# Seven block products in another order: 7 ahead of 5 in an attention block on one core

## The chip, the cores and the metric

The kernel runs on one core of a Trainium2 chip. The time is that of one execution on the device in microseconds (us), as the median of several runs. The engines are named as in the profile: PE is TensorE (matrix products into PSUM banks), PEld its weight loads, DVE is VectorE, ACT is ScalarE, POOL is GpSimd, SP is SyncE with its DMA queue. Each engine works through its own list of instructions in order; semaphores tie the lists together.

## The reference

Sixteen images of 512 channels by 32x32 pixels go through a group norm (32 groups) and one attention head over the 1024 pixels, and a residual is added:

```python
hn = _group_norm(x, gamma, beta)
qkv = jnp.einsum('bchw,oc->bohw', hn, qkv_w) + qkv_b[None, :, None, None]
q, k, v = jnp.split(qkv, 3, axis=1)          # each to (b, 1024, 512)
attn = jax.nn.softmax(jnp.einsum('bnc,bmc->bnm', q, k) * scale, axis=-1)
out = jnp.einsum('bnm,bmc->bnc', attn, v)
out = jnp.einsum('bchw,oc->bohw', out, proj_w) + proj_b[None, :, None, None]
return x + out
```

## The kernel before

The weights are folded first: q and k weights into one 512x512 matrix, v and projection weights into another. Then come sixteen images, and the kernel calls an image a batch. Each has four stages on PE. Stage t multiplies the image by the first folded matrix (2 rows of tiles, r = 0, 1), stage u multiplies it by the second (4 pairs of tiles, j = 0 to 3), stage s forms the scores (4 pairs, j = 0 to 3), and stage o multiplies the softmax by the result of u (8 tiles). Each number is held as two fp16 halves, so a product of blocks is three matmuls (lines L962, L963, L964 in the helper `three`) for each of two steps in depth: six matmuls.

Stages t, u and s use seven block products in place of eight, and additions on DVE and ACT. I call a row of t, or a pair of u or s, a *group*; a group is seven products into five banks (t, u) or six (s). `ORDER` is the order of the seven on PE. Product 2 accumulates into the bank of product 1 after ACT has copied that (in t and u); product 3 accumulates into the bank of product 5 after DVE has read that. The six or five readings on DVE are called steps here, k0 to k4 (t, u) or k0 to k5 (s):

- k0 adds product 6 to the copy of product 1 (L646 in t, L694 in u, L709 in s).
- k1 adds product 7 to the result of k0 (L649, L694, L712).
- k2 adds product 5 to the result of k1 (L655, L694, L703). PE's product 3 waits for k2.
- The rest read products 4 and 3 (and 2 in s) from their banks (L659 and L661, L694, L703). The last step reads the bank of product 5 again, which by then holds 5 and 3 together.

There are seven working banks. `USES` lists their uses in order, with the semaphore value that frees each; use n waits for use n - 7 (`free`). Between these steps DVE's list has other work: in stage t and u `t_low` (L668, the low halves of the result of t), in stage s `inverse` (L737, L739: the softmax sums, which wait for ACT's exponentials at L453), `p_low` (L743: low halves of the softmax), `row_max` (L726, L730, L733) and parts of the next image's norm. DVE's list in stage u is k0, k1, k2 of a pair, then for pairs 1 and 2 one `t_low`, then k3 and k4. POOL runs `u_low` (L319) in stage u, two for each pair, and k2 of pairs 2 and 3 waits for both of the pair two before (semaphore `u_lo`).

Stage s, for one pair on DVE, in this order:

```python
s_part(b, j, 0)
...
if j > 0:
    inverse(b, j - 1)
s_part(b, j, 1)
s_part(b, j, 2)
if j > 0:
    p_low(b, j - 1, 0)
```

Of the kernel before, what the change touches and what calls it, by code (L numbers as in the profile page):

```python
# [7 lines left out]
def attention_block_kernel(nc, x, gamma, beta, qkv_w, qkv_b, proj_w, proj_b, out):  # L8
# [28 lines left out]

    LEFT = {1: 0, 2: 1, 3: 6, 4: 2, 5: 3, 6: 4, 7: 5}
    RIGHT = {1: 0, 2: 1, 3: 2, 4: 6, 5: 3, 6: 4, 7: 5}
    ORDER = (1, 6, 5, 7, 2, 4, 3)  # L40
    NP = len(ORDER)
    TR, UJ, SJ = 2, MT // 2, MT // 2
    PER = {"t_act": 2 * TR, "t_dve": 5 * TR, "u_act": 2 * UJ, "u_dve": 5 * UJ,
# [2 lines left out]

    USES = []
    for r in range(TR):
        USES += [("t", r, 1, "t_act", 2 * r + 2), ("t", r, 6, "t_dve", 5 * r + 1), ("t", r, 5, "t_dve", 5 * r + 5),
                 ("t", r, 7, "t_dve", 5 * r + 2), ("t", r, 4, "t_dve", 5 * r + 4)]  # L50
    for j in range(UJ):
        USES += [("u", j, 1, "u_act", 2 * j + 2), ("u", j, 6, "u_dve", 5 * j + 1), ("u", j, 5, "u_dve", 5 * j + 5),
                 ("u", j, 7, "u_dve", 5 * j + 2), ("u", j, 4, "u_dve", 5 * j + 4)]
    for j in range(SJ):
        USES += [("s", j, 1, "s_act", j + 1), ("s", j, 6, "s_dve", 6 * j + 1), ("s", j, 5, "s_dve", 6 * j + 6),
                 ("s", j, 7, "s_dve", 6 * j + 2), ("s", j, 2, "s_dve", 6 * j + 4), ("s", j, 4, "s_dve", 6 * j + 5)]
    for i in range(2 * CT):
        USES += [("o", i, 0, "out", i + 1)]
    MB = 7
# [7 lines left out]
    with ctx:  # L67
# [79 lines left out]
        def srow(j, h):  # L147
            a = 3 + 4 * (j % 2) + 2 * h
            return tmp[:, a:a + 2, :].rearrange("p a n -> p (a n)")

        def eu(j):
            return mid[:, 2048 * (j % 2):2048 * (j % 2) + 3 * BW].rearrange("p (a n) -> p a n", n=BW)

        def uf(j):
            a = 2048 * (j % 2) + 3 * BW
            return mid[:, a:a + 4 * BW].rearrange("p (a b n) -> p a b n", a=2, n=BW)
# [47 lines left out]
        def wait(eng, s, per, batch, off):  # L204

            reg, c = batch
            if reg is None:
                if per * c + off > 0:
                    eng.wait_ge(s, per * c + off)
            else:  # L210
                assert per * (c + 1) + off > 0
                eng.wait_ge(s, reg * per + (per * c + off))
# [352 lines left out]
        def _(dve):  # L565
# [9 lines left out]
            def bk(kind, i, p):  # L575
                return bank[AT[kind, i, p] % MB]
# [60 lines left out]
                v.tensor_tensor(xl[:, p, s, :], f[:, s, :], xh[:, p, s, :], ALU.subtract).then_inc(xlo_done, 1)  # L637

            def t_part(b, r, k):
                pe_at = NP * r + (2, 4, 4, 6, 7)[k]  # L640
                wait(dve, full["t"], NP * TR, b, pe_at)
                own = lambda n: wait(dve, ev["t_dve"], PER["t_dve"], b, 5 * r + n)
                if k == 0:
                    own(0)
                    wait(dve, ev["t_act"], PER["t_act"], b, 2 * r + 1)
                    ins = v.tensor_tensor(et[:, 1, :], bk("t", r, 6)[:, :], et[:, 0, :], ALU.add)  # L646
                elif k == 1:
                    own(1)
                    ins = v.scalar_tensor_tensor(out=et[:, 2, :], in0=bk("t", r, 7)[:, :], scalar=ta[:, 2 + r:3 + r],  # L649
                                                 in1=et[:, 1, :], op0=ALU.add, op1=ALU.add)  # L650
                elif k == 2:
                    own(2)
                    if r > 0:
                        wait(dve, t_sum, 4 * TR, b, 4 * r - 3)
                    ins = v.tensor_tensor(tf[:, 2, :], bk("t", r, 5)[:, :], et[:, 2, :], ALU.add)  # L655
                elif k == 3:
                    if r > 0:
                        wait(dve, t_sum, 4 * TR, b, 4 * r)
                    ins = v.tensor_tensor(tf[:, 1, :], et[:, 2, :], bk("t", r, 4)[:, :], ALU.subtract)  # L659
                else:  # L660
                    ins = v.scalar_tensor_tensor(out=tf[:, 7, :], in0=bk("t", r, 5)[:, :], scalar=ta[:, r:r + 1],  # L661
                                                 in1=et[:, 1, :], op0=ALU.add, op1=ALU.add)
                ins.then_inc(ev["t_dve"], 1)
# [7 lines left out]
                                       op0=ALU.mult, op1=ALU.subtract).then_inc(t_lo, 1)  # L671

            def u_part(b, j, k):
                pe_at = NP * j + (2, 4, 4, 6, 7)[k]
                wait(dve, full["u"], NP * UJ, b, pe_at)
                own = lambda n: wait(dve, ev["u_dve"], PER["u_dve"], b, 5 * j + n)
                e, f = eu(j), uf(j)
                if k == 0:
                    own(0)
                    wait(dve, ev["u_act"], PER["u_act"], b, 2 * j + 1)  # L680
                    src, s, base, dst = bk("u", j, 6), US, e[:, 0, :], e[:, 1, :]
                elif k == 1:
                    own(1)
                    src, s, base, dst = bk("u", j, 7), US, e[:, 1, :], e[:, 2, :]
                elif k == 2:
                    own(2)
                    if j >= 2:
                        wait(dve, u_lo, 2 * UJ, b, 2 * (j - 2) + 2)
                    src, s, base, dst = bk("u", j, 5), US, e[:, 2, :], f[:, 1, 1, :]
                elif k == 3:  # L690
                    src, s, base, dst = bk("u", j, 4), -US, e[:, 2, :], f[:, 0, 1, :]
                else:
                    src, s, base, dst = bk("u", j, 5), US, e[:, 1, :], f[:, 1, 0, :]
                v.scalar_tensor_tensor(out=dst, in0=src[:, 0:BW], scalar=s, in1=base,  # L694
                                       op0=ALU.mult, op1=ALU.add).then_inc(ev["u_dve"], 1)

            def s_part(b, j, k):
                pe_at = NP * j + (2, 4, 4, 5, 6, 7)[k]
                wait(dve, full["s"], NP * SJ, b, pe_at)
                own = lambda n: wait(dve, ev["s_dve"], PER["s_dve"], b, 6 * j + n)  # L700

                def part(dst, a, c, op, h, m):
                    return v.tensor_tensor_reduce(out=dst, in0=a, in1=c, scale=1.0, scalar=-3.0e38, op0=op, op1=ALU.max,  # L703
                                                  accum_out=mx[:, j, h, m:m + 1])

                if k == 0:
                    own(0)
                    wait(dve, ev["s_act"], PER["s_act"], b, j + 1)
                    ins = v.tensor_tensor(et[:, 1, :], bk("s", j, 6)[:, :], et[:, 0, :], ALU.add)  # L709
                elif k == 1:  # L710
                    own(1)
                    ins = v.tensor_tensor(et[:, 2, :], bk("s", j, 7)[:, :], et[:, 1, :], ALU.add)  # L712
                elif k == 2:
                    own(2)
                    ins = part(srow(j, 1)[:, H:N], bk("s", j, 5)[:, :], et[:, 2, :], ALU.add, 1, 1)
                elif k == 3:
                    ins = part(srow(j, 0)[:, 0:H], bk("s", j, 2)[:, :], et[:, 0, :], ALU.add, 0, 0)
                elif k == 4:
                    ins = part(srow(j, 1)[:, 0:H], et[:, 2, :], bk("s", j, 4)[:, :], ALU.subtract, 1, 0)
                else:  # L720
                    ins = part(srow(j, 0)[:, H:N], bk("s", j, 5)[:, :], et[:, 1, :], ALU.add, 0, 1)
                ins.then_inc(ev["s_dve"], 1)
# [167 lines left out]
            def one(b, last):  # L890
                bn = nxt(b)
                first = b[1] == 0
                for k in range(3):
                    t_part(b, 0, k)
# [60 lines left out]
        def _(pe):  # L955
# [24 lines left out]
            def t_row(b, r):  # L980
                w = slice(r * P, r * P + P)
                for p in ORDER:
                    if p == 7 and r == 0 and b[1] == 0:
                        pe.wait_ge(bt_read, CT)
                    if p == 2:
                        wait(pe, ev["t_act"], PER["t_act"], b, 2 * r + 1)
                        dst = bank[AT["t", r, 1] % MB]
                    elif p == 3:
                        wait(pe, ev["t_dve"], PER["t_dve"], b, 5 * r + 3)
                        dst = bank[AT["t", r, 5] % MB]  # L990
                    else:
                        dst = free(b, ("t", r, p))
                    i, j = LEFT[p], RIGHT[p]
                    three(dst[:, :], lambda k: ((ah[:, k, i, w], al[:, k, i, w]), (xh[:, k, j, :], xl[:, k, j, :])), 2,
                          p not in (2, 3), p not in (1, 5)).then_inc(full["t"], 1)

            def u_pair(b, m):
                w = slice(m * P, m * P + P)
                for p in ORDER:
                    if p == 2:  # L1000
# [11 lines left out]
            def s_pair(b, m):  # L1012
                w = slice(m * P, m * P + P)
                for p in ORDER:
                    if p == 3:
# [116 lines left out]
```

## Time and profile before

| what | value |
|---|---|
| median of 3 runs | 1926.43 us (1926.04 to 1926.51) |
| the profiled execution, its own time | 1927.71 us |
| its span in the trace | 1926.0 us |
| granted clock of PE over the span, share of full speed | 0.994 |
| PE busy | 1887.9 us, 98% of the span |
| DVE, ACT, POOL busy | 66%, 47%, 32% of the span |
| one image in the middle of the run | 116.0 us |

The profiled execution is 1.7 us longer than its span: that lies ahead of the first and behind the last instruction. A time in a row is in us from the start of the span. A matmul in a row has a modelled end, 0.27 us (257 columns) or 0.38 us (512 columns) after its start, while the next one starts 0.11 or 0.215 us after it; so a pause of PE is best read from starts.

### The profile page before, as it was taken

What the parts mean: (1) busy time and instruction counts of PE and PEld (TensorE: products, weight loads), DVE (VectorE), ACT (ScalarE), POOL (GpSimd) and SP (SyncE); (2) the same over time, 40 slices, a digit from 0 to 9 for tenths busy, and PEclk for the clock granted to TensorE, in tenths of its full rate; (3) what the DMA queues carried; (4) which work ended last, traced back from release to release, by engine and by line L of the source; (5) the groups of instructions that cost most, each with busy time, mean ns of one, the idle gap of its engine ahead of it and who ended that gap; (6) DMA issues with size and microseconds to landing.
All of it is one profiled execution on the core that took longest, in us unless ns stands there. A gap on an engine that the chain in (4) does not pass through costs nothing.

```text
span 1926.0 us, 25675 instructions
## 1 busy us (share of the span) xinstructions
PE 1887.9 (98%) x9987; PEld 981.6 (51%) x9987; DVE 1267.1 (66%) x2402; ACT 896.8 (47%) x1178; POOL 612.3 (32%) x399
## 2 busy tenths in 40 slices
PE   8799999999999999999999999999999999999999
PEld 4444646446464554646446464554645446464454
DVE  7875666667667575676667657575676666667563
ACT  4444453535446254553535546254553535545251
POOL 1403434143342323433143342323433043341320
PEclk9899999999999999999999999999999999999999
DMA  4035061451605326061351715326062351615224
GB/s 175 23 61 158 15 155 51 72 148 31 161 28 117 103 49 170 6 157 57 66 153 23 164 34 101 118 44 167 9 151 69 66 153 23 163 35 86 90 45 109
DMA packets 350842, 173.67 MB, mean 90 GB/s; under 512 B 274920, under 2 KB 340480, under 8 KB 350720
## 3 DMA queue, kind: packets, MB, share of 16 engines
q1 hardware_dynamic: 350672, 172.02, 36.7%
q8 instruction: 78, 1.28, 0.3%
q14 instruction: 44, 0.36, 0.1%
q10 hardware_dynamic: 48, 0.01, 0.0%
HBM read 71.32 MB, written 33.55 MB: 54 GB/s over the span
## 4 chain that ended last, share of the span: by engine, by line
PE 84%; DVE 11%; issue 2%; ACT 1%; DMA 0%; SPq 0%; POOL 0%; DVEq 0%; ACTq 0%
PE bank L962 28%; PE bank L964 28%; PE bank L963 28%; DVE tmp L703 2%; DVE mid L743 2%; DVE mid L694 1%; DVE tmp L712 1%; ACT tmp L453 1%; DVE tmp L709 1%; DMA xs<-in_x 0%; DVE xl L637 0%; DVE st L585 0%; DVE al L841 0%; DVE bl L879 0%; DVE rinv L737 0%
## 5 line engine op out<-in xcount | busy, mean ns | idle before, releaser
L963 PE MATMUL bank<-ptl,uu 128*128 128x512 f16 x1024 | 388.1, 379 | 0.0
L964 PE MATMUL bank<-pth,uu 128*128 128x512 f16 x1024 | 388.1, 379 | 0.0
L962 PE MATMUL bank<-pth,uu 128*128 128x512 f16 x1024 | 388.1, 379 | 0.0
L962 PE MATMUL bank<-xh,top 128*128 128x512 f16 x896 | 340.6, 380 | 3.6 <-DVE mx L703 2.5
L964 PE MATMUL bank<-xh,top 128*128 128x512 f16 x896 | 340.3, 380 | 0.0
L963 PE MATMUL bank<-xl,top 128*128 128x512 f16 x896 | 340.1, 380 | 0.0
L325 POOL TENSOR_TENSOR top<-top 128x512 f32<-128x512 f32 x30 | 60.9, 2029 | 642.2 <-ACT top L384 642.2
L962 PE MATMUL bank<-bh,xh 128*128 128x257 f16 x896 | 246.0, 275 | 16.2 <-DVE mid L694 11.0
L964 PE MATMUL bank<-bh,xl 128*128 128x257 f16 x896 | 245.3, 274 | 0.0
L963 PE MATMUL bank<-bl,xh 128*128 128x257 f16 x896 | 245.1, 274 | 0.0
L743 DVE SCALAR_TENSOR_TENSOR mid<-tmp,rsc,mid 128x1024 f16<-128x1024 f32 x128 | 179.0, 1408 | 45.6 <-ACT mid L464 45.6
L453 ACT ACTIVATE tmp<-tmp,nbias,esc 128x1024 f32<-128x1024 f32 x128 | 157.9, 1235 | 96.8 <-DVE nbias L733 96.8
L637 DVE TENSOR_TENSOR xl<-top,xh 128x1536 f16<-128x1536 f32 (+1 forms) x64 | 141.5, 2215 | 83.8 <-ACT xh L394 77.0
L309 POOL TENSOR_TENSOR tmp<-tmp 128x512 f32<-128x512 f32 x32 | 40.5, 1266 | 474.9 <-DVE tmp L661 390.1
L319 POOL TENSOR_TENSOR uu<-mid,uu 128x512 f16<-128x512 f32 x128 | 164.2, 1304 | 58.2 <-ACT uu L435 57.4
L962 PE MATMUL bank<-xh,ah 128*128 128x512 f16 x448 | 170.8, 381 | 9.0 <-DVE xl L637 7.6
L694 DVE SCALAR_TENSOR_TENSOR mid<-bank,mid 128x257 f32<-128x257 f32 x320 | 129.9, 422 | 69.1 <-PE bank L964 56.9
L963 PE MATMUL bank<-xl,ah 128*128 128x512 f16 x448 | 170.6, 381 | 0.0
L964 PE MATMUL bank<-xh,al 128*128 128x512 f16 x448 | 170.5, 381 | 0.0
L668 DVE SCALAR_TENSOR_TENSOR top<-tmp,top 128x1536 f16<-128x1536 f32 x64 | 160.6, 2509 | 4.7 <-ACT top L413 4.7
L962 PEld LDWEIGHTS bank<-pth,uu 128*128 128x128 f16 x1024 | 100.3, 98 | 120.7
L964 PEld LDWEIGHTS bank<-pth,uu 128*128 128x128 f16 x1024 | 100.2, 98 | 120.8
(158 smaller groups left out, 2705.7 us busy)
## 6 DMA issues: line engine op xcount, KB each, us to landing
ob<-in_x SPq DMA_DIRECT2D x128, 256.0 KB, 3.5
out<-ob SPq DMA_DIRECT2D x128, 256.0 KB, 3.2
xs<-in_x SPq DMA_DIRECT2D x15, 2048.0 KB, 9.0
pth<-in_L_conv_qkv_w SPq DMA_DIRECT2D x8, 256.0 KB, 4.5
xs<-in_x SPq DMA_DIRECT2D x4, 512.0 KB, 7.7
pth<-mid SPq DMA_TRANSPOSE x128, 3.3
ptl<-mid SPq DMA_TRANSPOSE x128, 3.3
ptl<-in_L_conv_proj_w SPq DMA_DIRECT2D x1, 1024.0 KB, 10.5
```

What stands on the lines that cost most here:

```text
L309: g.tensor_tensor(tf[:, 3, :], tf[:, 7, :], tf[:, 2, :], ALU.add).then_inc(t_sum, 1)
L319: g.tensor_tensor(ul[:, j + UJ * h, :].rearrange("p (i n) -> p i n", i=2), uf(j)[:, h, :, 0:CH], uh[:, j + UJ * h, :].rearrange("p (i n) - ...
L325: g.tensor_tensor(f[:, 5, :], f[:, 2, :], f[:, 3, :], ALU.subtract).then_inc(x_sum, 1)
L453: a.activation(srow(j, h), srow(j, h), ACT.Exp, bias=nbias[:, j, h:h + 1], scale=esc[:, 0:1], accum_out=ssum[:, j, h:h + 1]).then_inc(exp_ ...
L637: v.tensor_tensor(xl[:, p, s, :], f[:, s, :], xh[:, p, s, :], ALU.subtract).then_inc(xlo_done, 1)
L668: v.scalar_tensor_tensor(out=tl[:, r, s, :].rearrange("p s n -> p (s n)"), in0=tf[:, s, :].rearrange("p s n -> p (s n)"), scalar=FT, in1=t ...
L694: v.scalar_tensor_tensor(out=dst, in0=src[:, 0:BW], scalar=s, in1=base, op0=ALU.mult, op1=ALU.add).then_inc(ev["u_dve"], 1)
L703: return v.tensor_tensor_reduce(out=dst, in0=a, in1=c, scale=1.0, scalar=-3.0e38, op0=op, op1=ALU.max, accum_out=mx[:, j, h, m:m + 1])
L743: v.scalar_tensor_tensor(out=phl(j, h, 1), in0=srow(j, h), scalar=rsc[:, j, h:h + 1], in1=phl(j, h, 0), op0=ALU.mult, op1=ALU.subtract).th ...
L962: mm(dst, wh, mh, start=(start and k == 0), stop=False, skip_group_check=True)
L963: mm(dst, wh, ml, start=False, stop=False, skip_group_check=True)
L964: ins = mm(dst, wl, mh, start=False, stop=(stop and k == n - 1), skip_group_check=True)
```

## The change

Product 7 goes ahead of product 5. `USES` is reordered to match, so 7 takes the third bank of a group and 5 the fourth. DVE keeps its order of steps; k1 now waits for three products of its group in place of four. In the first row of the first image the wait for `bt_read` moves from product 7 to product 5, that is, it stays ahead of the fourth product.

```diff
-    ORDER = (1, 6, 5, 7, 2, 4, 3)
+    ORDER = (1, 6, 7, 5, 2, 4, 3)
...
     for j in range(UJ):
-        USES += [("u", j, 1, "u_act", 2 * j + 2), ("u", j, 6, "u_dve", 5 * j + 1), ("u", j, 5, "u_dve", 5 * j + 5),
-                 ("u", j, 7, "u_dve", 5 * j + 2), ("u", j, 4, "u_dve", 5 * j + 4)]
+        USES += [("u", j, 1, "u_act", 2 * j + 2), ("u", j, 6, "u_dve", 5 * j + 1), ("u", j, 7, "u_dve", 5 * j + 2),
+                 ("u", j, 5, "u_dve", 5 * j + 5), ("u", j, 4, "u_dve", 5 * j + 4)]
...
             def t_part(b, r, k):
-                pe_at = NP * r + (2, 4, 4, 6, 7)[k]
+                pe_at = NP * r + (2, 3, 4, 6, 7)[k]
...
             def u_part(b, j, k):
-                pe_at = NP * j + (2, 4, 4, 6, 7)[k]
+                pe_at = NP * j + (2, 3, 4, 6, 7)[k]
...
             def s_part(b, j, k):
-                pe_at = NP * j + (2, 4, 4, 5, 6, 7)[k]
+                pe_at = NP * j + (2, 3, 4, 5, 6, 7)[k]
...
             def t_row(b, r):
                 w = slice(r * P, r * P + P)
                 for p in ORDER:
-                    if p == 7 and r == 0 and b[1] == 0:
+                    if p == 5 and r == 0 and b[1] == 0:
                         pe.wait_ge(bt_read, CT)
```

The same exchange is made in the lines of `USES` for t and s.

Here is DVE's list in stage u of an image, from k0 of pair 2 over the `t_low` behind it (L668) to the first steps of pair 3, with the banks that it reads and the semaphores that it waits for. Before:

```order
L694 SCALAR_TENSOR_TENSOR mid<-bank0,mid 128x257 [waits u_act_evac,u_dve_evac,u_full]
L694 SCALAR_TENSOR_TENSOR mid<-bank2,mid 128x257 [waits u_dve_evac,u_full]
L694 SCALAR_TENSOR_TENSOR mid<-bank1,mid 128x257 [waits u_lo,u_dve_evac,u_full]
L668 SCALAR_TENSOR_TENSOR top<-tmp,top 128x2048 [waits t_hi]
L694 SCALAR_TENSOR_TENSOR mid<-bank3,mid 128x257 [waits u_full]
L694 SCALAR_TENSOR_TENSOR mid<-bank1,mid 128x257 [waits u_full]
```

And in the change:

```order
L694 SCALAR_TENSOR_TENSOR mid<-bank0,mid 128x257 [waits u_act_evac,u_dve_evac,u_full]
L694 SCALAR_TENSOR_TENSOR mid<-bank1,mid 128x257 [waits u_dve_evac,u_full]
L694 SCALAR_TENSOR_TENSOR mid<-bank2,mid 128x257 [waits u_lo,u_dve_evac,u_full]
L668 SCALAR_TENSOR_TENSOR top<-tmp,top 128x2048 [waits t_hi]
L694 SCALAR_TENSOR_TENSOR mid<-bank3,mid 128x257 [waits u_full]
L694 SCALAR_TENSOR_TENSOR mid<-bank2,mid 128x257 [waits u_full]
```

No instruction changes its place on DVE; k1 reads the bank of PE's third product (now 7) and k2 and k4 the bank of its fourth (now 5).

Here is PE's list at the end of a pair of stage s, product 3 of the pair (`top` and `xh` are the operands of s), as a piece of the difference:

```order
 L963 MATMUL bank0<-xl,top 128x512
 L964 MATMUL bank0<-xh,top 128x512
-L962 MATMUL bank4<-xh,top 128x512
-L963 MATMUL bank4<-xl,top 128x512
-L964 MATMUL bank4<-xh,top 128x512
+L962 MATMUL bank5<-xh,top 128x512
+L963 MATMUL bank5<-xl,top 128x512
+L964 MATMUL bank5<-xh,top 128x512
```

Product 3 is still the seventh, and accumulates into the bank of product 5, which is now one further on.

## Rows read from the trace of the kernel before

**Rows 1.** The page: the span and PE's busy time.

```profile
span 1926.0 us, 25675 instructions
...
PE 1887.9 (98%) x9987; PEld 981.6 (51%) x9987; DVE 1267.1 (66%) x2402; ACT 896.8 (47%) x1178; POOL 612.3 (32%) x399
```

**Rows 2.** Waits of PE, whole span: us in total, times, longest.

```profile
PE bank L962 <- DVE mid L694: 11.0, 30, 0.8
...
PE bank L962 <- DVE mx L703: 2.5, 2, 2.2
```

**Rows 3.** Windows: one image; busy us of each engine, PE's clock, DMA.

```profile
348.00:464.00 116.00, 115.21 (x617) 59.90 (x616) 76.79 (x145) 55.01 (x73) 38.62 (x24) 1.00 0.38 91
```

**Rows 4.** PE's timeline about four starts of product 3: start, duration.

```profile
321.44 0.28 PE L962 MATMUL bank<-bh,xh 128*128 128x257 f16 x1 [0.48 <-DVE mid L694]
...
335.10 0.27 PE L963 MATMUL bank<-bl,xh 128*128 128x257 f16 x1
335.20 0.27 PE L964 MATMUL bank<-bh,xl 128*128 128x257 f16 x1
335.71 0.28 PE L962 MATMUL bank<-bh,xh 128*128 128x257 f16 x1 [0.23 <-DVE mid L694]
...
361.99 0.38 PE L963 MATMUL bank<-xl,top 128*128 128x512 f16 x1
362.20 0.38 PE L964 MATMUL bank<-xh,top 128*128 128x512 f16 x1
362.49 0.39 PE L962 MATMUL bank<-xh,top 128*128 128x512 f16 x1
...
371.35 0.38 PE L964 MATMUL bank<-xh,top 128*128 128x512 f16 x1
371.81 0.39 PE L962 MATMUL bank<-xh,top 128*128 128x512 f16 x1
```

**Rows 5.** DVE's timeline in stage u, pairs 1 to 3.

```profile
324.95 0.43 DVE L694 SCALAR_TENSOR_TENSOR mid<-bank,mid 128x257 f32<-128x257 f32 x1 [0.89 <-PE bank L964]
325.48 0.43 DVE L694 SCALAR_TENSOR_TENSOR mid<-bank,mid 128x257 f32<-128x257 f32 x1
325.82 2.10 DVE L668 SCALAR_TENSOR_TENSOR top<-tmp,top 128x1536 f16<-128x1536 f32 x1
...
328.69 0.43 DVE L694 SCALAR_TENSOR_TENSOR mid<-bank,mid 128x257 f32<-128x257 f32 x1
329.57 0.42 DVE L694 SCALAR_TENSOR_TENSOR mid<-bank,mid 128x257 f32<-128x257 f32 x1 [0.46 <-PE bank L964]
330.09 0.43 DVE L694 SCALAR_TENSOR_TENSOR mid<-bank,mid 128x257 f32<-128x257 f32 x1
330.43 2.99 DVE L668 SCALAR_TENSOR_TENSOR top<-tmp,top 128x2048 f16<-128x2048 f32 x1
...
335.23 0.42 DVE L694 SCALAR_TENSOR_TENSOR mid<-bank,mid 128x257 f32<-128x257 f32 x1
```

**Rows 6.** POOL's timeline over the same stretch.

```profile
325.18 1.13 POOL L319 TENSOR_TENSOR uu<-mid,uu 128x512 f16<-128x512 f32 x1
...
326.26 2.65 POOL L319 TENSOR_TENSOR uu<-mid,uu 128x512 f16<-128x512 f32 x1
...
329.07 1.13 POOL L319 TENSOR_TENSOR uu<-mid,uu 128x512 f16<-128x512 f32 x1 [0.15 <-ACT uu L435]
...
330.15 1.13 POOL L319 TENSOR_TENSOR uu<-mid,uu 128x512 f16<-128x512 f32 x1
```

**Rows 7.** DVE's timeline, the fifth image: `t_low` of 1536 elements.

```profile
674.48 1.75 DVE L668 SCALAR_TENSOR_TENSOR top<-tmp,top 128x1536 f16<-128x1536 f32 x1
```

**Rows 8.** DVE's timeline in stage s, pair 1.

```profile
350.22 0.17 DVE L739 TENSOR_SCALAR rsc<-rinv 128x2 f32<-128x2 f32 x1
350.83 0.69 DVE L712 TENSOR_TENSOR tmp<-bank,tmp 128x512 f32<-128x512 f32 x1 [0.44 <-PE bank L964]
```

**Rows 9.** ACT's timeline: the exponentials of pair 1.

```profile
357.27 1.25 ACT L453 ACTIVATE tmp<-tmp,nbias,esc 128x1024 f32<-128x1024 f32 x1 [0.53 <-DVE nbias L733]
```

More of the change, by code:

```diff
@@ L48, in attention_block_kernel @@
     for r in range(TR):
-        USES += [("t", r, 1, "t_act", 2 * r + 2), ("t", r, 6, "t_dve", 5 * r + 1), ("t", r, 5, "t_dve", 5 * r + 5),
-                 ("t", r, 7, "t_dve", 5 * r + 2), ("t", r, 4, "t_dve", 5 * r + 4)]
+        USES += [("t", r, 1, "t_act", 2 * r + 2), ("t", r, 6, "t_dve", 5 * r + 1), ("t", r, 7, "t_dve", 5 * r + 2),
+                 ("t", r, 5, "t_dve", 5 * r + 5), ("t", r, 4, "t_dve", 5 * r + 4)]
     for j in range(UJ):
-        USES += [("u", j, 1, "u_act", 2 * j + 2), ("u", j, 6, "u_dve", 5 * j + 1), ("u", j, 5, "u_dve", 5 * j + 5),
-                 ("u", j, 7, "u_dve", 5 * j + 2), ("u", j, 4, "u_dve", 5 * j + 4)]
+        USES += [("u", j, 1, "u_act", 2 * j + 2), ("u", j, 6, "u_dve", 5 * j + 1), ("u", j, 7, "u_dve", 5 * j + 2),
+                 ("u", j, 5, "u_dve", 5 * j + 5), ("u", j, 4, "u_dve", 5 * j + 4)]
     for j in range(SJ):
-        USES += [("s", j, 1, "s_act", j + 1), ("s", j, 6, "s_dve", 6 * j + 1), ("s", j, 5, "s_dve", 6 * j + 6),
-                 ("s", j, 7, "s_dve", 6 * j + 2), ("s", j, 2, "s_dve", 6 * j + 4), ("s", j, 4, "s_dve", 6 * j + 5)]
+        USES += [("s", j, 1, "s_act", j + 1), ("s", j, 6, "s_dve", 6 * j + 1), ("s", j, 7, "s_dve", 6 * j + 2),
+                 ("s", j, 5, "s_dve", 6 * j + 6), ("s", j, 2, "s_dve", 6 * j + 4), ("s", j, 4, "s_dve", 6 * j + 5)]
     for i in range(2 * CT):
```

## The prediction, on record before the changed kernel was run

> **What bounds the kernel now.** I began with the page: PE is busy for 1887.9 of 1926.0 us [rows 1], so no other engine can set the time except through PE's pauses. The windows by image say how large these are in steady work: an image takes 116.0 us, PE is busy for 115.21 of them at full clock [rows 3]. Between matmuls that nothing holds back, starts lie 0.11 us (u) or 0.215 us (t, s, o) apart [rows 4], and the change alters neither their number nor their shapes. So the change can win only pauses, and lose only by making new ones.
>
> Where they are: the waits put 11.0 us in 30 times on k steps of stage u [rows 2]. This list misses pauses shorter than the modelled tail of a matmul, so I went through PE's starts over the whole trace. An image has four pauses, all ahead of product 3, which waits for k2:
>
> - u, pair 0: the seventh product starts at 321.44 after 0.48 us of visible wait; with the 0.16 by which the modelled end of the matmul before overhangs the next start (0.27 - 0.11), 0.64 us by starts.
> - u, pair 3: 335.20 to 335.71 is 0.51 against 0.11, a pause of 0.40.
> - s, pair 2: 362.20 to 362.49 is 0.29 against 0.215, a pause of 0.075.
> - s, pair 3: 371.35 to 371.81 is 0.46 against 0.215, a pause of 0.245 [rows 4].
>
> The pattern repeats almost to the hundredth. The two of u come in 15 images each (the 30 waits; 15 x (0.48 + 0.23) is 10.7 of the 11.0 us), the two of s in 14 (not in the first image and not in the last). Together 1.36 us an image is all that this change could touch in steady work; the larger stalls of the first image are behind weight preparation and the first norm.
>
> **What the change does, step by step.** Nothing is added or removed: as many matmuls, weight loads, DVE steps and DMAs. The one thing moved is when k1 may start: after the third product of a group, that is 0.66 us (six times 0.11) earlier in u, 1.29 us in t and s. k2 needs 5, which ends fourth as before, and can start then if k1 is through. Where DVE waited for PE at k1, k2 and all that is queued behind it come earlier by at most one step: 0.53 us in u (324.95 to 325.48 [rows 5]), about 0.8 in t and s, where a step reads 512 columns and not 257. Banks: the last bank to be freed (that of 5) now stands one place later in its group, so its next user comes one product later; the bank of 7 is freed at k1 and is used one product earlier, with over a microsecond to spare in each group I checked. No new wait there.
>
> *Stage t* gains nothing. k1 and k2 come earlier, but k3 and k4 wait for products 4 and 3 themselves, and `t_low`, POOL's sums and the next stage hang on k4.
>
> *u, pair 0* keeps its pause. DVE comes to k0 late, out of a `t_low` that itself hangs on product 3 of t, when all products that k0 to k2 need are already there.
>
> *u, pair 3.* Here the late instruction is k2 at 335.23 [rows 5], the fifth DVE instruction behind the `t_low` of 2048 elements at 330.43, which takes 2.99 us; none of those between waits for PE in the timeline. So the question is whether that `t_low` ends earlier. In pair 1, k2 could start at 324.95 in place of 325.48, and `t_low` at 325.29 in place of 325.82. But POOL's first L319 has begun at 325.18 [rows 6] and the `t_low` seems to work only once it has ended: 325.18 + 1.13 is 326.31, and 327.92, where `t_low` ends, is 1.61 later. Undisturbed it takes 1.75 [rows 7]. The second L319, from 326.26, takes 2.65 in place of 1.13 and ends 0.99 us after `t_low`. The two engines exclude each other in these operations. So this `t_low` still ends at 327.92, and k0 of pair 2 stays at 328.69. Now k1: before, it waited until 329.57 for the fourth product; the third is there 0.66 sooner, at 328.91, so it starts at 328.69 + 0.53 = 329.22, k2 at 329.75, and the second `t_low` at 329.75 + 0.34 = 330.09. POOL's two L319 start at 329.07 and 330.15 [rows 6]. Before, `t_low` came at 330.43, after the second of them, and finished 2.14 us after that one's end (331.28). Now it comes 0.06 us ahead of the second. If it is let in when the first ends, at 330.20, it ends at about 332.35 in place of 333.42, k2 of pair 3 is then bound by product 5, seven products after 329.57, at 334.2, and ends near 334.6, and product 3 starts without a pause. That saves 0.40 us an image, 15 x 0.40 = 6.0 us. If POOL goes first, `t_low` ends at 333.42 as before and this term is nothing. I take the first: at 325.82 against 326.26 DVE was let in ahead of the later POOL instruction, and there is no row in which the later starter won.
>
> The Trainium skill's page "SBUF — State Buffer", section "SBUF: two separate sides", says that of a DVE operation with two SBUF inputs and a GpSimd operation whichever starts first gets the shared ports for the whole instruction and the other blocks. The trace agrees with the exclusion (1.13 stretched to 2.65). By the rule DVE at 330.09 would go ahead of POOL at 330.15, which makes the sum that of this term in full; with a margin of 0.06 us it is a thin verdict.
>
> *s, pairs 2 and 3.* In pair 1, k1 waited for PE from the end of L739 (350.22 + 0.17 = 350.39) to 350.83, 0.44 us [rows 8]; with 7 third it is there 1.29 us sooner, and k1 follows at 350.39 or a little before. k2 comes a step later, near 351.2; product 5 is there when 7 was before, for 350.83, and doesn't hold it. Behind it DVE's list is dense: `p_low`, k3, `p_low`, k5, row maxima, the small norm steps of the next image, and none of them waits for PE in pairs 1 and 2 before k2 of pair 2. The exponentials of pair 1 waited 0.53 us for the maxima [rows 9], so ACT follows too. I therefore shift this whole chain by 0.44 us. k2 of pair 2 had made PE late by 0.075, k2 of pair 3 by 0.245 more; 0.32 in all, under 0.44. Both pauses go: 14 x 0.32 = 4.5 us.
>
> **The sum.** 6.0 + 4.5 = 10.5 us. The profiled execution would take 1927.7 - 10.5 = 1917.2 (span 1915.5); it stood 1.3 us above the median, so the median comes to 1926.4 - 10.5 = 1915.9 us. The bounds: the term of u is 0 or 6.0, since no row shows who is let in at a margin of 0.06 us; the term of s is at least 0 and at most 4.5, and 14 x (0.32 - 0.44) being negative it has 0.12 us an image in hand.
>
> **The rivals.**
>
> 1. *POOL goes first at 330.15* (or k2 of pair 2 comes 0.1 us later than I reckon). Only s gains: 1926.4 - 4.5 = 1921.9 us. For it: the margin of 0.06 us, and L319 pairs run back to back (330.15 lies before the end of the first), so POOL may keep what it holds. Against: at 326.26 it did not keep it. 20%.
> 2. *Only u gains*, as something else in s binds k2, say the exponentials or `p_high` on ACT: 1926.4 - 6.0 = 1920.4 us. Against: ACT had 0.53 us of waiting just there. 4%.
> 3. *Nothing to be measured*: the pauses are as long as before because DVE is late through its own list, or what is won in one is given back in the next (pair 0 of u keeps 0.64 us and could grow). 1923 to 1927 us. 13%.
> 4. *Slower, by POOL*: k2 of u's pair 3 waits for `u_lo`, both L319 of pair 1. If DVE goes first, the second of them ends about 0.99 us after `t_low`, near 333.35, and k2 would go at 334.2. Should POOL be put back again, k2 comes later than its old 335.23 and PE pauses more than now: from 1.9 us of further delay on, 15 times each. To be 0.2% (3.9 us) slower after the 4.5 us of s, it takes 0.56 us beyond that point, 1930.3 us or more. For it: POOL's 2.65 shows that one such loss costs 1.5 us. Against: after pair 2 no `t_low` is left in u to put it back. 5%.
>
> **How the numbers follow.** My forecast, both terms, has 58%; the rivals 20, 4, 13 and 5. Less than 0.2%, 3.9 us, is about what a measurement of this kernel can tell from no change. The first two rivals and the forecast are faster by more than that (4.5 us is near the edge), so 0.82 faster, 0.13 same, 0.05 slower. The range goes from 1914.0, the forecast with 2 us for pauses that I have missed, to 1924.0, beyond rival 1 and a part of rival 3. The forecast's own range is 1914.5 to 1917.5.
>
> **What would show it.** In the changed trace: four pauses an image become one (0.64 us in u, pair 0), an image takes about 115.3 us; the `t_low` of 2048 elements starts near 0.34 us earlier against the pair and takes about 2.3 in place of 2.99 us, while the second L319 of pair 1 takes over 2.5; k1 of s, pair 1, no longer waits for PE but follows L739. I am wrong if `t_low` takes over 3 us and ends where it did (rival 1), if product 3 of s still starts late, or if there is a pause at a place other than product 3.

## The result, and the profile after

The changed kernel takes 1916.28 us, the median of 6 runs (1915.04 to 1916.69), against 1926.47 us for the kernel before, measured beside it: a ratio of 0.9946 with a 95% interval of 0.9933 to 0.9959. The forecast was 1915.9 us. The profiled execution has a span of 1915.0 us, 11.0 us under that of before; 10.5 were forecast.

PE's waits over the whole span (us in total, times, longest):

```profile
PE bank L962 <- DVE mid L694: 7.5, 15, 0.8
```

Of the 30 waits on k steps of u [rows 2], 15 are left. One image in the middle, in the windows (busy us of PE, PEld, DVE, ACT, POOL, then clock and DMA):

```profile
347.30:462.55 115.25, 114.77 (x618) 60.14 (x617) 76.74 (x145) 55.06 (x73) 40.69 (x24) 1.00 0.39 92
```

It took 116.0 us before, with 0.79 us of PE not busy [rows 3]; now it takes 115.25 with 0.48 not busy. PE's timeline at the same four starts of product 3 (start, duration):

```profile
319.42 0.27 PE L964 MATMUL bank<-bh,xl 128*128 128x257 f16 x1
320.18 0.28 PE L962 MATMUL bank<-bh,xh 128*128 128x257 f16 x1 [0.48 <-DVE mid L694]
...
333.83 0.27 PE L963 MATMUL bank<-bl,xh 128*128 128x257 f16 x1
333.94 0.27 PE L964 MATMUL bank<-bh,xl 128*128 128x257 f16 x1
334.06 0.27 PE L962 MATMUL bank<-bh,xh 128*128 128x257 f16 x1
...
359.89 0.38 PE L964 MATMUL bank<-xh,top 128*128 128x512 f16 x1
360.10 0.38 PE L962 MATMUL bank<-xh,top 128*128 128x512 f16 x1
...
368.95 0.38 PE L964 MATMUL bank<-xh,top 128*128 128x512 f16 x1
369.17 0.38 PE L962 MATMUL bank<-xh,top 128*128 128x512 f16 x1
```

Against [rows 4]: the distance from the last matmul of product 4 into product 3 of u's pair 3 was 0.51 us and is 0.12; those of s were 0.29 and 0.46 and are 0.21 and 0.22. Only the first, in pair 0 of u, is as it was, with 0.48 us of visible wait.

DVE's timeline in stage u of this image:

```profile
323.69 0.42 DVE L694 SCALAR_TENSOR_TENSOR mid<-bank,mid 128x257 f32<-128x257 f32 x1 [0.23 <-PE bank L964]
324.03 2.63 DVE L668 SCALAR_TENSOR_TENSOR top<-tmp,top 128x1536 f16<-128x1536 f32 x1
...
327.95 0.43 DVE L694 SCALAR_TENSOR_TENSOR mid<-bank,mid 128x257 f32<-128x257 f32 x1
328.47 0.42 DVE L694 SCALAR_TENSOR_TENSOR mid<-bank,mid 128x257 f32<-128x257 f32 x1
328.81 2.28 DVE L668 SCALAR_TENSOR_TENSOR top<-tmp,top 128x2048 f16<-128x2048 f32 x1
```

And POOL's: the first L319 of pair 0, beside the first L668, then the pair of L319 beside the second L668:

```profile
323.93 1.12 POOL L319 TENSOR_TENSOR uu<-mid,uu 128x512 f16<-128x512 f32 x1
...
327.80 1.12 POOL L319 TENSOR_TENSOR uu<-mid,uu 128x512 f16<-128x512 f32 x1 [0.15 <-ACT uu L435]
328.88 3.20 POOL L319 TENSOR_TENSOR uu<-mid,uu 128x512 f16<-128x512 f32 x1
```

The reader is to see three things against [rows 5] and [rows 6]. The first `t_low` starts 0.53 us earlier against PE and gains nothing: it takes 2.63 us in place of 2.10 and ends where it did, since POOL had begun at 323.93, 0.10 us ahead of it. k1 of pair 2 (327.95) has lost its wait of 0.46 us for PE. And the second `t_low`, at 328.81, is now 0.07 us ahead of L319 at 328.88; it takes 2.28 in place of 2.99, and L319 takes 3.20 in place of 1.13.

The second `t_low` wins this race in 14 of the 15 images behind the first one. In the sixth image DVE and PE were later by another 0.35 us in pair 0, as in the same image of the trace of before ([rows 7], which count from 0), for a reason that I don't know, and it started 0.12 us behind L319 (DVE's timeline, then POOL's):

```profile
674.90 3.16 DVE L668 SCALAR_TENSOR_TENSOR top<-tmp,top 128x2048 f16<-128x2048 f32 x1
```

```profile
674.78 1.13 POOL L319 TENSOR_TENSOR uu<-mid,uu 128x512 f16<-128x512 f32 x1
```

In stage s, pair 1, k1 follows L739 at once, where it waited for PE before [rows 8]:

```profile
348.55 0.17 DVE L739 TENSOR_SCALAR rsc<-rinv 128x2 f32<-128x2 f32 x1
348.63 0.69 DVE L712 TENSOR_TENSOR tmp<-bank,tmp 128x512 f32<-128x512 f32 x1
```

### The profile page after: what moved, and what is told of

It reads as the page before. It is cut to its first block, busy times and chain, and to the rows that moved or that the text cites. A ratio compares the mean times of both kernels' runs of the same rounds, so it can differ in the third digit from the quotient of the medians.

```text
span 1915.0 us, 25675 instructions
## 1 busy us (share of the span) xinstructions
PE 1880.5 (98%) x9987; PEld 984.3 (51%) x9987; DVE 1267.5 (66%) x2402; ACT 896.2 (47%) x1178; POOL 642.6 (34%) x399
## 4 chain that ended last, share of the span: by engine, by line
PE 95%; DVE 3%; issue 1%; DMA 0%; POOL 0%; ACT 0%; ACTq 0%; DVEq 0%
PE bank L962 32%; PE bank L963 31%; PE bank L964 31%; PE bank L1053 1%; DVE xl L637 0%; DVE mid L694 0%; DVE al L841 0%; DVE st L585 0%; DVE bl L879 0%; DVE al L845 0%; DMA vrow<-in_L_conv_proj_b 0%; DVE bl L883 0%; DVE am L858 0%; DVE am L807 0%; PE ps_small L1036 0%
## 5 line engine op out<-in xcount | busy, mean ns | idle before, releaser
L319 POOL TENSOR_TENSOR uu<-mid,uu 128x512 f16<-128x512 f32 x128 | 194.5, 1541 | 26.6 <-ACT uu L435 25.3
L668 DVE SCALAR_TENSOR_TENSOR top<-tmp,top 128x1536 f16<-128x1536 f32 x64 | 159.3, 2489 | 4.7 <-ACT top L413 4.7
L962 PEld LDWEIGHTS bank<-pth,uu 128*128 128x128 f16 x1024 | 100.3, 98 | 120.8
L963 PEld LDWEIGHTS bank<-ptl,uu 128*128 128x128 f16 x1024 | 100.2, 98 | 120.7
## 6 DMA issues: line engine op xcount, KB each, us to landing
ptl<-in_L_conv_proj_w SPq DMA_DIRECT2D x1, 1024.0 KB, 10.5
```

The source lines that it names most:

```text
L319: g.tensor_tensor(ul[:, j + UJ * h, :].rearrange("p (i n) -> p i n", i=2), uf(j)[:, h, :, 0:CH], uh[:, j + UJ * h, :].rearrange("p (i n) - ...
L668: v.scalar_tensor_tensor(out=tl[:, r, s, :].rearrange("p s n -> p (s n)"), in0=tf[:, s, :].rearrange("p s n -> p (s n)"), scalar=FT, in1=t ...
L962: mm(dst, wh, mh, start=(start and k == 0), stop=False, skip_group_check=True)
L963: mm(dst, wh, ml, start=False, stop=False, skip_group_check=True)
```

## The experiments

**One stage at a time.** The order of products, `USES` and k1's wait are set for each stage by itself, the other two as before:

```diff
-    ORDER = (1, 6, 5, 7, 2, 4, 3)
+    ORDER = {k: (1, 6, 7, 5, 2, 4, 3) if k in "u" else (1, 6, 5, 7, 2, 4, 3) for k in "tus"}
...
             def u_part(b, j, k):
-                pe_at = NP * j + (2, 4, 4, 6, 7)[k]
+                pe_at = NP * j + (2, 3, 4, 6, 7)[k]
```

Stage t alone:

> Products 7 and 5 change places in stage t alone. My theory: the gain is the sum of pauses of PE ahead of product 3 in u (pair 3) and s (pairs 2 and 3), and t has none in steady work, so 1926.4 us, no change, and the four pauses of an image (0.64, 0.40, 0.075, 0.245 us) stay. Rival, that k1 and k2 being early in t lets the late steps of DVE in u start earlier: the first pause of u would shrink, and up to 15 x 0.64 = 9.6 us would come from here.

Measured: 1927.18 us against 1927.31 of the kernel before, ratio 0.9999 (0.9991 to 1.0008). No change; the four pauses are there with 0.64, 0.39, 0.075 and 0.245 us.

Stage u alone:

> The exchange in stage u alone. My theory: only the 0.40 us pause of pair 3 goes, 15 times, so about 1926.4 - 6.0 = 1920.4 us, and the two pauses of s (0.075 and 0.245 us) are still there. Rival, that u's gain is what pulls the chain of s forward: all of the 10 us comes from here, 1916.3 us.

Measured: 1921.72 us, ratio 0.9971 (0.9960 to 0.9983), 5.6 us less. Pair 3 of u has no pause. That of s is still there, as PE's timeline shows:

```profile
361.08 0.38 PE L964 MATMUL bank<-xh,top 128*128 128x512 f16 x1
361.37 0.39 PE L962 MATMUL bank<-xh,top 128*128 128x512 f16 x1
```

Stage s alone:

> The exchange in stage s alone. My theory: the pauses of pairs 2 and 3 go, 14 x 0.32 = 4.5 us, so about 1921.9 us, and u keeps both of its pauses (0.64 and 0.40). Rival, that s profits only because u is earlier: no change, 1926.4 us.

Measured: 1922.70 us, ratio 0.9976 (0.9967 to 0.9985), 4.6 us less; u keeps its 0.64 and 0.39, s has no pause. The three gains, 0.1 + 5.6 + 4.6, make 10.3 us, and all three stages together gave 10.2. They don't need one another.

**The order without the earlier k1.** The changed kernel, with k1's wait put back:

```diff
-                pe_at = NP * j + (2, 3, 4, 6, 7)[k]
+                pe_at = NP * j + (2, 4, 4, 6, 7)[k]
```

(and the same in t and s).

> Order and banks as in the change in all three stages, but k1 waits for four products of its group as before. My theory: the gain is k1's earlier start and nothing else, so it is gone: 1926.4 us, with all four pauses back. Rival, that the place of the banks or the order on PE itself gives the gain: 1916.3 us. If k2, whose product is fourth in both, were what counts, it would also be 1916.3.

Measured: 1927.44 us against 1927.31, ratio 1.000 (0.9991 to 1.0009). All four pauses are back, pair 3 of u for one:

```profile
334.08 0.27 PE L964 MATMUL bank<-bh,xl 128*128 128x257 f16 x1
334.58 0.28 PE L962 MATMUL bank<-bh,xh 128*128 128x257 f16 x1 [0.22 <-DVE mid L694]
```

So neither the order on PE nor the place of the banks is worth anything by itself. The whole gain is that k1 may start one product sooner, which the new order makes possible.

**The race of `t_low` with POOL, first try.** One tiny copy on DVE ahead of the second `t_low`, or behind it. The added lines shift the numbers: in these kernels `t_low` is L669 or L670, `u_low` L320 or L321, u's k steps L695 or L696.

```diff
                     for k in range(3):
                         u_part(b, j, k)
+                    if j == 2:
+                        v.tensor_copy(idle[:, :], sc[:, 0:2])
                     if 1 <= j < 3:
                         t_low(b, 1, j - 1)
```

> The changed kernel with one tiny DVE copy (128x2 into a scratch tile that nobody reads) ahead of the t_low of 2048 elements in pair 2 of u. In the changed kernel that t_low starts 0.07 us ahead of POOL's second L319 and takes 2.28 us. My theory, that the earlier starter gets the shared access whole: the copy puts t_low behind L319, it takes about 3 us again, ends 1 us later, and PE's pause of 0.40 us in pair 3 is back, 15 x 0.39 = 5.9 us: about 1922.2 us. Rival, that DVE is let in by priority or because POOL must give up what it holds after each instruction: t_low still goes first, and the copy costs nothing, 1916.3 us.

Measured: 1916.83 us, ratio 0.9944 (0.9931 to 0.9956), as fast as the changed kernel. My expectation fell, and DVE's timeline, then POOL's, say why:

```profile
327.89 0.16 DVE L914 COPY idle<-sc 128x2 f32<-128x2 f32 x1
327.96 2.28 DVE L669 SCALAR_TENSOR_TENSOR top<-tmp,top 128x2048 f16<-128x2048 f32 x1
```

```profile
327.96 3.27 POOL L320 TENSOR_TENSOR uu<-mid,uu 128x512 f16<-128x512 f32 x1
```

The copy moved `t_low` by 0.07 us only, which used up nearly all of its lead. To the hundredth both start at 327.96, but the trace has nanoseconds: `t_low` is 4 ns ahead here, and 4 to 8 ns ahead in 14 of the 15 images, and each time it takes 2.28 us. In the remaining image it is 6 ns behind. DVE's timeline, POOL's and PE's of that image:

```profile
1134.81 3.27 DVE L669 SCALAR_TENSOR_TENSOR top<-tmp,top 128x2048 f16<-128x2048 f32 x1
```

```profile
1134.81 1.12 POOL L320 TENSOR_TENSOR uu<-mid,uu 128x512 f16<-128x512 f32 x1
```

```profile
1139.86 0.27 PE L967 MATMUL bank<-bh,xl 128*128 128x257 f16 x1
1140.37 0.28 PE L965 MATMUL bank<-bh,xh 128*128 128x257 f16 x1 [0.23 <-DVE mid L695]
```

There `t_low` lost, and pair 3's pause of 0.40 us is back (0.51 between starts, against 0.11), in this image alone. So this run does speak for my theory against its rival of a DVE that is always let in, but by one image of 15. A clear margin is needed.

> Control for the kernel before: the same tiny copy, but behind that t_low, ahead of k3 of pair 2. DVE has as much to do as there, but the race with POOL is not touched. My theory: k2 of pair 3 has about 0.4 us to spare, so no change from the changed kernel, 1916.3 us. If a mere 0.1 to 0.2 us of DVE work were what costs, it would be as slow as the copy ahead.

Measured: 1921.42 us, ratio 0.9969 (0.9957 to 0.9980), 5.1 us slower than the changed kernel and 4.6 slower than the copy ahead, which ran beside it, where I expected nothing. The same copy, in DVE's timeline behind `t_low`, then POOL's timeline:

```profile
329.02 2.28 DVE L669 SCALAR_TENSOR_TENSOR top<-tmp,top 128x2048 f16<-128x2048 f32 x1
331.22 1.09 DVE L916 COPY idle<-sc 128x2 f32<-128x2 f32 x1
```

```profile
329.10 3.19 POOL L320 TENSOR_TENSOR uu<-mid,uu 128x512 f16<-128x512 f32 x1
```

`t_low` won its race again (2.28 us, L320 beside it 3.19). But then POOL got the access, and a copy of two elements per partition lasted 1.09 us in place of 0.16: it ends at 332.31, with L320 (332.29). Pair 3's pause is back with 0.33 us; 15 times that is 5.0 us, about the loss measured. The control was none: it had put a second race behind the first.

**The race, second try.** Three tiny operations that read PSUM and not SBUF, ahead of `t_low` or behind it:

```diff
+                    if j == 2:
+                        for i in range(3):
+                            v.tensor_scalar(idle[:, 8 * i:8 * i + 8], ps_va[:, 0:8], 1.0, None, ALU.mult)
```

> The changed kernel with three tiny DVE operations (128x8, read from PSUM, written to a scratch tile that nobody reads) ahead of the t_low of 2048 elements in pair 2 of u. The earlier copy read SBUF and moved t_low by 0.08 us only, to a tie with POOL's L319, which t_low still won. Three of these should start it 0.2 to 0.3 us later, clear behind POOL. My theory, the earlier request wins: t_low takes about 3 us again, the second L319 1.13, and the pause of pair 3 is back with 0.39 us, 15 times: about 1922 us. Rival, DVE is always let in between two instructions of POOL: t_low still takes 2.3 us, L319 over 3, and the time stays at 1916.3 us.

Measured: 1922.46 us, ratio 0.9979 (0.9970 to 0.9988), 6 us slower than the changed kernel. DVE's timeline, then POOL's:

```profile
330.99 0.15 DVE L915 TENSOR_SCALAR idle<-ps_small 128x8 f32<-128x8 f32 x1
331.06 3.13 DVE L669 SCALAR_TENSOR_TENSOR top<-tmp,top 128x2048 f16<-128x2048 f32 x1
```

```profile
330.91 1.13 POOL L320 TENSOR_TENSOR uu<-mid,uu 128x512 f16<-128x512 f32 x1
```

`t_low` starts 0.15 us behind L320 and loses, in this image as in all 15: 3.13 us, L320 undisturbed at 1.13, and pair 3's pause is 0.40 us again.

> Control: the same three operations behind that t_low. The copy behind t_low, which read SBUF, lasted 1.09 us because L319 had the access by then, and cost 5 us. These have no input in SBUF. My theory: they take 0.1 to 0.2 us each while L319 runs beside them, k2 of pair 3 has about 0.6 us to spare, no pause comes back, 1916.3 us. Rival, that any DVE instruction there waits for POOL: the first of them lasts about 1 us and the time is about 1921.5 us as with the copy.

Measured: 1916.79 us, ratio 0.9949 (0.9935 to 0.9963), the changed kernel's time. DVE's timeline shows the three in 0.30 us beside a running L320:

```profile
328.72 2.28 DVE L669 SCALAR_TENSOR_TENSOR top<-tmp,top 128x2048 f16<-128x2048 f32 x1
330.92 0.30 DVE L917 TENSOR_SCALAR idle<-ps_small 128x8 f32<-128x8 f32 x3
```

In one image of 15 `t_low` came late for another reason, 0.28 us behind L320, took 3.00 us, and pair 3 paused; in the others it won.

So the same 0.2 to 0.3 us of DVE work costs 5.7 us (1916.79 to 1922.46) on one side of `t_low` and nothing on the other. What counts is the order of two starts, not DVE's load. Over the traces of the changed kernel and of these four variants, `t_low` started 0.004 to 0.08 us ahead 57 times and went first each time, and 0.006 to 0.51 us behind 18 times and waited each time.

**The last pause.** Pair 0's 0.64 us were outside the change. The `t_low` ahead of it is cut in two, one half behind k2 of pair 0. `t_lo` then counts five per image, and POOL's second sum waits for the second half:

```diff
             def t_low(b, r, k):
-                s = slice(0, 3) if k == 0 else slice(3, NP)
-                wait(dve, t_hi, 2 * TR, b, 2 * r + k + 1)
+                s = (slice(0, 3), slice(3, NP), slice(3, 5), slice(5, NP))[k]
+                wait(dve, t_hi, 2 * TR, b, 2 * r + min(k, 1) + 1)
...
-                t_low(b, 0, 1)
+                t_low(b, 0, 2)
                 for j in range(UJ):
                     for k in range(3):
                         u_part(b, j, k)
+                    if j == 0:
+                        t_low(b, 0, 3)
```

> The changed kernel, with the t_low that stands ahead of u's pair 0 cut in two halves of 1024 elements: one where it was, the other behind k2 of pair 0. It aims at the last pause, 0.64 us an image. My theory: this pause is DVE coming out of that t_low too late by 0.64 us, and 1.1 us less of work ahead of k0 ends it, 15 x 0.64 = 9.6 us, so 1906.7 us, perhaps up to 1 us more where pair 3 becomes tight (its k2 has then almost nothing to spare). Rival, that the pause only moves: POOL's second sum waits for the second half, some 1.5 us later than now, and the low halves behind it make k2 of pair 2 or 3 late; then 1912 to 1917 us.

Measured: 1905.93 us (1904.57 to 1906.88), ratio to the kernel before 0.9888 (0.9874 to 0.9901). The changed kernel with the copy ahead, run beside it and as fast as the changed kernel, took 1916.83: the cut is worth 10.9 us, where 9.6 were reckoned. Between the traces of the changed kernel and of this one, 10.1 us of the difference lie behind the start of stage u in the second image and 2.1 ahead of it; no row says whether these 2.1 come from the cut. The windows, one image:

```profile
340.00:454.60 114.60, 114.60 (x618) 60.26 (x617) 76.88 (x146) 55.05 (x72) 40.67 (x24) 1.00 0.40 92
```

PE is busy for all of it. The rival was half right: POOL did come late, and k2 of pair 2 now waits for it, 0.49 us in DVE's timeline, but PE doesn't pause for it, so it had that much to spare:

```profile
325.17 0.42 DVE L696 SCALAR_TENSOR_TENSOR mid<-bank,mid 128x257 f32<-128x257 f32 x1 [0.49 <-POOL uu L321]
```

The same cut on the order of before:

> The same cut of t_low on the kernel before, with the old order 5, 7. My theory: the pause of pair 0 goes (9.6 us), and as PE is then 0.64 us earlier against DVE and POOL, k1 of pair 2 no longer waits for the fourth product and t_low wins its race too, so the pause of pair 3 may go as well (6.0 us); those of s stay. 1911 us if both go, 1917 if only the first. Rival, that the cut is worth nothing: 1926.4 us.

Measured: 1915.00 us, ratio 0.9935 (0.9922 to 0.9949), between my two figures. By PE's starts pair 0 has no pause, pair 3 has 0.24 (0.40 before), and s keeps 0.054 and 0.234: (0.64 + 0.16) x 15 is 12.0 of the 12.2 us. Why pair 3 loses just 0.16 the timelines of PE, DVE and POOL show:

```profile
333.33 0.27 PE L968 MATMUL bank<-bh,xl 128*128 128x257 f16 x1
333.68 0.28 PE L966 MATMUL bank<-bh,xh 128*128 128x257 f16 x1
```

```profile
328.29 0.43 DVE L696 SCALAR_TENSOR_TENSOR mid<-bank,mid 128x257 f32<-128x257 f32 x1 [0.17 <-POOL uu L321]
328.63 2.75 DVE L670 SCALAR_TENSOR_TENSOR top<-tmp,top 128x2048 f16<-128x2048 f32 x1
```

```profile
329.20 3.17 POOL L321 TENSOR_TENSOR uu<-mid,uu 128x512 f16<-128x512 f32 x1
```

`t_low` is ahead of the second L321 of the pair, but it starts 4.81 us ahead of the time at which product 3 could go (333.44), and in the kernel before it was 4.88 (330.43 to 335.31): k2 of pair 2 waits 0.17 us for POOL. It takes 0.24 us less (2.75 for 2.99), and so ends 0.17 earlier. The order 7, 5 is worth 9.1 us on top of the cut (1915.0 to 1905.9). The pauses that it still finds there, 0.24 in 15 images and 0.29 in 14, make 7.7; the rest I can't assign. For the most part the two edits take different pauses, but 0.16 us of pair 3's pause can be had by either.

## Why the prediction was right

**What bounds the kernel.** Right: PE's pauses and nothing else. The spacing of unhindered matmuls did not move, and the kernel without pauses in steady work takes 114.60 us an image, which is 116.0 less the 1.36 reckoned, to within 0.04.

**The term of s, 4.5 us.** Right in place and size: 4.6 us alone. The shift of DVE's chain was 0.53 us, not 0.44, because k1 starts 0.08 us after the start of L739 (348.55 to 348.63) and does not wait for its end. There was the more in hand.

**The term of u, 6.0 us.** Right in place, size and mechanism: 5.6 us alone. Both `t_low` behaved as worked out, the first ending where it did, the second let in ahead of POOL, with 0.07 us where 0.06 was reckoned. I gave this 58% and called the margin thin. It is: 4 ns ahead `t_low` is still first, 6 ns behind it has lost, and where it is 0.15 us behind in every image the term is gone. The order of steps was reasoned from rows and came true, but that a lead reckoned at 0.06 us came out as 0.07 and not as less than nothing was in part luck: in one image of 15 it did not hold. Rival 1, 1921.9 us, is what the three PSUM operations produced on purpose (1922.46).

**t and pair 0 of u, nothing.** Right by the run of t alone and by the 0.48 us of wait that stayed.

**The sum.** 10.5 us forecast, 10.2 in the medians, 11.0 in the spans of the two profiled executions. From the start of stage u in the second image (200.86 us before, 200.33 after) to the end the two spans differ by 10.5 us, as forecast; the other 0.5 lie in the first image. There stage u begins behind a wait of 5.2 us with matmuls 0.21 us apart in place of 0.11: in the trace of before from 79.6 to 83.9 us, in that of after from 80.0 to about 83.2; the granted clock from 80.0 to 83.3 us was 0.50 and 0.53, against 1.00 from 84 us on. The traces of stage t alone and of the order without the earlier k1, which have all four pauses, reach the same place at 200.10 and 199.73 us. So the first image differs by more than 0.5 us between executions of kernels that gain nothing, and the 0.5 needs no part of the change; why it differs is not shown.

**Rival 4, POOL late for k2.** It named k2 of pair 3, which shows no wait for POOL in the changed kernel: the second L319 of pair 1 ends at 332.08, as reckoned. With `t_low` cut, the wait appears at k2 of pair 2, and costs nothing as long as it is within what k2 has to spare.

**The page of the Trainium skill** on SBUF, "SBUF — State Buffer", section "SBUF: two separate sides", held where it says that the first to start has the shared ports for the whole of its instruction: 0.07 ahead wins (2.28 and 3.20 us), 0.15 behind loses (3.13 and 1.13 us), and so do 4 ns ahead and 6 ns behind.

## What to carry to other kernels

When the bounding engine is 98% busy, list its pauses by the starts of its instructions, multiply each by how often it comes, and ask of an edit only which of them it ends; here that gave the time to 0.4 us. An input that comes one step earlier is worth something only where the reader's engine waits for it and everything behind it up to the next pause is queued work. Where two engines exclude each other, a gain may hang on which starts first by less than 0.01 us: read the race in every image of the trace, and to the nanosecond, before you call it a tie. Test it with a small operation ahead, and take one that does not itself need what they contend for.

## What the runs showed of the hardware

A DVE copy of 128x2 elements from SBUF lasted 1.09 us, not 0.16, beside a POOL sum; DVE operations of 128x8 elements that read PSUM took 0.30 us for three beside such a sum. With the DVE operation 4 ns ahead in the trace (327.96 for both, to the hundredth) it went first, and POOL's took 3.27 us in place of 1.12; with it 6 ns behind (1134.81 for both), POOL's took 1.12 and DVE's 3.27 in place of 2.28. The access is not kept from one POOL operation to the next: `t_low` goes in between two that follow each other without a gap.
